# LSTM plus mixture-of-experts kernel: the second expert layer from three f16 products instead of one f32 product, and the copies of routed results on ScalarE

## The chip, the cores and the metric

The kernel runs on one core of a Trainium2 chip. The metric is the device time of one execution in microseconds. Before the change it is 474.87 us, the median of 3 runs (474.56 to 475.65).

## The reference

```python
# x (32,128,128); an LSTM over 128 time steps, 32 rows, width 128
def step(carry, xw_t):                      # xW = x @ Wx + b, all steps
    a = xw_t + prev_h @ Wh                  # 4 gates of 128
    i, f, o = sigmoid(...); g = tanh(...)
    next_c = f * prev_c + i * g
    next_h = o * tanh(next_c)
# then, on all 4096 rows of h:
normed = h * rsqrt(mean(h^2) + 1e-08) * norm_weight
shared = maximum(normed @ sw1 + sb1, 0) @ sw2 + sb2        # 128 -> 512 -> 128
probs = sigmoid(normed @ router_w.T)                       # 8 experts, top 2
w = scores / (sum(scores) + 1e-06)
expert e: maximum(normed @ ew1[e] + eb1[e], 0) @ ew2[e] + eb2[e]
out = x + shared + sum over the two chosen experts of w * expert
```

## The kernel before

The program is written engine by engine, with a semaphore for each dependence. All five engines go through the same numbered steps, 185 of them (`PLAN.end`). Steps 0 to 127 each hold one LSTM step. TensorE adds the products of the last h (12 matmuls of 32 columns, L878), ScalarE takes the tanh of the gates (L521), VectorE forms the cell (L800, L803), ScalarE takes its tanh (L530), and VectorE writes h in a high and a low f16 part (L808 to L811). Every fourth step also turns a group of 128 rows (L892 to L895).

The experts' work is cut into 131 units of 128 rows. 32 units are of the shared expert and 99 are routed; four of them make a quad. `layer1` (L944 to L949) writes a unit's 512 hidden values to a PSUM bank: one bias matmul of 512 columns and, for each of four blocks, three f16 matmuls of 128 columns (high by high, high by low, low by high). ScalarE's `relu` (L516) moves them to SBUF as f32. `layer2` (L962, L964) multiplies them by the second weights in f32: one bias matmul and four f32 matmuls, which the trace records as eight. `PLAN` puts a unit's layer 1 in one step and its layer 2 in the next, so that in a step TensorE has, in this order: the LSTM matmuls, layer 1 of unit u, layer 2 of unit u-1, and the x product of a coming group (L838). 82 units lie in LSTM steps, 24 of them shared and 58 routed. The other 49 follow the last LSTM step, 8 shared and 41 routed.

Which expert a routed unit needs is known only when the kernel runs. TensorE's queue loads a packed word for a quad (L930) and works out an expert number and from it the addresses of weights and biases, in register instructions that stand in the same queue between the matmuls. A shared unit has fixed addresses and none of them. VectorE's `take_eo` adds a shared quad's result to x (L777) or copies a routed quad's to SBUF (L780), from which it is stored, gathered by row (L491) and added with the router's weights (L789, L791). `route` ranks the experts of a chunk of groups, on VectorE, in `compare` and `count` steps (compare at 34, 58, 90, 122 and 130; count at 38, 62, 94, 126 and 133). `prepare` sets up the first layer's f16 parts: nine row maxima (L659), scales (L662 to L675, with one transpose on TensorE, L993), then a high part on ScalarE (L571) and a low part on VectorE (L680) for each of nine experts, in steps 15 to 24. Bias rows are split between them (`PARTS`).

Of the kernel before, what the change touches and what calls it, by code (L numbers as in the profile page):

```python
# [5 lines left out]
I32 = mybir.dt.int32  # L6
BF16 = mybir.dt.bfloat16
F16 = mybir.dt.float16
ALU = mybir.AluOpType
# [19 lines left out]
W1_SCALE = 2.0 ** 14  # L29
X_SCALE = 2.0 ** 9  # L30
# [20 lines left out]
W1_UNITS = 8  # L51
W1_AT = MAX_AT + X + 3
W1_ORDER = [SHARED, *range(E)]
PARTS = [slice(SHARED, SHARED + 1), slice(ROW_B2 + SHARED, ROWS), slice(0, 4), slice(ROW_B2, ROW_B2 + 4), slice(4, 8), slice(ROW_B2 + 4, ROW_B2 + 8)]
PART_AT = [W1_AT, W1_AT + 1, W1_AT + X + 1, W1_AT + X + 2, W1_AT + X + 8, W1_AT + X + 9]
# [160 lines left out]
def adaln_ffn_kernel(nc, x, cond, Wx, Wh, b, nw, rw, sw1, sb1, sw2, sb2, ew1, eb1, ew2, eb2, out):  # L216
    ctx = ExitStack()
    with ctx:
# [17 lines left out]
        w2 = sb("w2", [128, KT, X, 128])  # L236
# [31 lines left out]
        w1_row_max = sb("w1_row_max", [D, X])  # L268
        w1_peak, w1_max, w1_most, w1_top, w1_top_inv = (sb(n, [D, 1]) for n in ("w1_peak", "w1_max", "w1_most", "w1_top", "w1_top_inv"))
        w1_col, bias_unit, z_unit = (sb(n, [D, 1]) for n in ("w1_col", "bias_unit", "z_unit"))  # L270
# [29 lines left out]
        h = [sb(f"h{i}", [128, HID]) for i in range(H_SLOTS)]  # L300
        eo_sb = [sb(f"eo_sb{i}", [128, QU, D]) for i in range(EO_SLOTS)]
        got = [sb(f"got{i}", [128, 2, D]) for i in range(G_SLOTS)]
# [22 lines left out]
        s_w1_max, s_w1_turned, s_w1_unit = sem("w1_max_step"), sem("w1_max_turned"), sem("w1_unit_step")  # L325
        s_w1_hi, s_w1_lo = sem("w1_hi_done"), sem("w1_lo_done")
# [12 lines left out]
        s_z, s_relu, s_l2 = sem("z_done"), sem("relu_done"), sem("layer2_done")  # L339
        s_eo_read = sem("eo_read")  # L340
# [18 lines left out]
        def _(sp):  # L359
# [25 lines left out]
            sp.dma_start(w2[:, :, SHARED, :], sw2.rearrange("(k p) o -> p k o", p=128)).then_inc(s_w2_in, 16)  # L385
            for k in range(KT):
                sp.dma_start(w2[:, k, 0:E, :], ew2[:, k * 128:(k + 1) * 128, :].rearrange("e p o -> p e o")).then_inc(s_w2_in, 16)
# [5 lines left out]
            for s in range(PLAN.end):  # L393
# [4 lines left out]
                if s in PLAN.out_at and not PLAN.out_at[s].shared:  # L398
                    q = PLAN.out_at[s]
                    sp.wait_ge(s_eo_read, q.i + 1)  # L400
# [94 lines left out]
        def _(act):  # L495
# [16 lines left out]
            def relu(q, j):  # L512
                u = q.unit0 + j
                act.wait_ge(s_z, u + 1)
                wait(act, s_l2, u - H_SLOTS + 1)
                nc.scalar.activation(h[u % H_SLOTS][:, :], z_ps[u % Z_SLOTS][:, :], ACT.Relu, scale=z_unit[:, 0:1]).then_inc(s_relu, 1)  # L516

            for s in range(PLAN.end):
# [26 lines left out]
                for j in part_step(s, 0):  # L545
                    part = PARTS[j]
                    act.wait_ge(s_rows_in, 12 * 16)
                    act.wait_ge(s_w1_unit, W1_UNITS)
                    if j > 1:
                        act.wait_ge(s_part[j - 2], PART_STEPS)  # L550
                    if part.start < ROW_B:
                        nc.scalar.mul(b_raw[:, part, :], b_raw[:, part, :], bias_unit[0:96, 0:1]).then_inc(s_part[j], 1)
                    else:
                        nc.scalar.copy(part_hi[j % 2][:, 0:part.stop - part.start, :], b_raw[:, part, :]).then_inc(s_part[j], 2)
                for j in part_step(s, 1):
                    part = PARTS[j]
                    if part.start < ROW_B:
                        act.wait_ge(s_part[j], 1)
                        nc.scalar.copy(part_hi[j % 2][:, 0:part.stop - part.start, :], b_raw[:, part, :]).then_inc(s_part[j], 1)
# [8 lines left out]
                if W1_AT <= s < W1_AT + X:  # L568
                    e = W1_ORDER[s - W1_AT]
                    act.wait_ge(s_w1_unit, W1_UNITS)  # L570
                    nc.scalar.mul(w1[:, 0, :, e, :], w1_raw[:, e, :].rearrange("p (k m) -> p k m", k=KT), w1_col[:, 0:1]).then_inc(s_w1_hi, 1)  # L571

        @block.vector
        def _(dve):
# [66 lines left out]
            w1_max_step = chain(s_w1_max)  # L641
# [378 lines left out]
```

## Time and profile before

| | before |
|---|---|
| median of 3 runs | 474.87 us |
| the profiled execution's own time | 475.01 us |
| its span, first to last instruction | 473.3 us |
| TensorE matmuls busy | 399.7 us, 84% |
| VectorE busy | 239.7 us, 51% |
| ScalarE busy | 206.1 us, 44% |
| mean granted TensorE clock | 0.931 |

The span is what the rows of the trace add up to; 1.7 us of the execution lie around it. The busy time of a matmul is from its start to its modelled end, and matmuls overlap, so that the distance between two starts, not the duration, says what a matmul costs in a row of them.

### The profile page before, as it was taken

To read this page: it belongs to the slowest core of one execution; us is meant where nothing else is said; L and a number is where in the kernel's file an instruction comes from. 1 tells how busy PE (TensorE), PEld (TensorE's weight loads), DVE (VectorE), ACT (ScalarE), POOL (GpSimd) and SP (SyncE) were. 2 spreads that over 40 slices of the span, in tenths; PEclk is the share of its full clock that TensorE was granted. 3 is DMA by queue.
4 is the path that set the end of the run, shared out by engine and by line. 5 is a ranking of instruction groups with operands and counts; after the bars stand their busy time and mean duration, and the time that the engine had idled before them with its cause. 6 is when DMAs were issued, how large, how long until landed. Compare 5 with 4: busy or idle time off the path is not lost.

```text
span 473.3 us, 14213 instructions
## 1 busy us (share of the span) xinstructions
PE 399.7 (84%) x4870; PEld 351.4 (74%) x4870; DVE 239.7 (51%) x1136; ACT 206.1 (44%) x582; POOL 154.6 (33%) x246
## 2 busy tenths in 40 slices
PE   3766686559669999999999999999999999999950
PEld 3544475349448889999987999988878998888840
DVE  5686866684553764455677444664863132001231
ACT  2334766544334455455544455545533332322310
POOL 5000100016610055006701655710057772001751
PEclk9999998558758999999999999999999999999985
DMA  5562360491041235123431323243134446122331
GB/s 176 191 180 87 95 186 1 119 244 47 34 102 24 38 85 103 46 64 80 99 73 40 114 81 85 58 102 46 42 97 117 112 97 135 40 68 64 90 107 28
DMA packets 83707, 42.50 MB, mean 90 GB/s; under 512 B 37779, under 2 KB 80183, under 8 KB 83642
## 3 DMA queue, kind: packets, MB, share of 16 engines
q1 hardware_dynamic: 79258, 32.68, 27.9%
q0 software_dynamic: 4096, 8.40, 6.2%
q8 instruction: 45, 0.74, 0.7%
q10 hardware_dynamic: 288, 0.52, 0.3%
q14 instruction: 20, 0.16, 0.1%
HBM read 11.63 MB, written 21.36 MB: 70 GB/s over the span
## 4 chain that ended last, share of the span: by engine, by line
PE 70%; DVE 14%; ACT 7%; issue 6%; DMA 1%; POOL 1%; POOLq 0%; DVEq 0%; ACTq 0%
PE eo_ps L964 26%; PE gate_ps L878 8%; PE z_ps L947 7%; PE z_ps L944 7%; PE z_ps L949 6%; PE z_ps L948 6%; PE gate_ps L838 4%; ACT gates L521 3%; PE eo_ps L962 3%; DVE uv L800 2%; ACT tanh_c L530 2%; DVE gates L803 2%; DVE h_a L808 2%; PE gate_ps L834 1%; PE misc_ps L892 1%
## 5 line engine op out<-in xcount | busy, mean ns | idle before, releaser
L964 PE MATMUL eo_ps<-w,h 128*128 (+1 forms) x1048 | 148.6, 285 | 0.0
L964 PEld LDWEIGHTS eo_ps<-w,h 128*128 128x128 f32 x1048 | 127.5, 192 | 2.4 <-issue 0.2
L516 ACT ACTIVATE h<-z_ps,z_unit 128x512 f32<-128x512 f32 x131 | 89.6, 684 | 82.4 <-PE z_ps L949 78.5
L947 PE MATMUL z_ps<-x_parts,w 128*128 128x128 f16 x524 | 101.1, 224 | 0.1
L949 PE MATMUL z_ps<-x_parts,w 128*128 128x128 f16 x524 | 101.2, 223 | 0.0
L948 PE MATMUL z_ps<-x_parts,w 128*128 128x128 f16 x524 | 100.2, 222 | 0.0
L521 ACT ACTIVATE gates<-gate_ps,unit 128x128 f32<-128x128 f32 x128 | 47.0, 367 | 88.8 <-PE gate_ps L878 83.0
L491 POOL DMA_INDIRECT got<-eo_sorted,place x64 | 61.3, 957 | 67.3 <-DMA eo_sorted<-eo_sb 45.5
L878 PEld LDWEIGHTS gate_ps<-h_a,wh_parts 128*128 128x128 f16 x1016 | 42.2, 100 | 51.1 <-DVE h_a L808 49.0
L479 POOL DMA_INDIRECT x_sorted<-x_row,place x64 | 62.7, 980 | 52.5 <-DVE place L758 35.2
L878 PE MATMUL gate_ps<-h_a,wh_parts 128*128 128x32 f16 x1016 | 47.1, 181 | 37.6 <-DVE h_a L808 37.6
L800 DVE SCALAR_TENSOR_TENSOR uv<-gates 128x64 f32<-128x64 f32 x128 | 28.8, 225 | 93.7 <-ACT gates L521 92.7
L467 POOL TENSOR_TENSOR sum_eps<-sum_sq,eps_rms 128x1 f32<-128x1 f32 x32 | 6.4, 199 | 185.6 <-ACT square L527 185.5
L838 PE MATMUL gate_ps<-x_t,wx 128*128 128x128 f32 x256 | 63.6, 340 | 0.0
L948 PEld LDWEIGHTS z_ps<-x_parts,w 128*128 (+1 forms) x524 | 52.4, 100 | 14.4 <-issue 1.6
L530 ACT ACTIVATE tanh_c<-gates 128x32 f32<-128x32 f32 x128 | 29.4, 229 | 70.7 <-DVE gates L803 70.4
L944 PE MATMUL z_ps<-picks,bias 96*128 96x512 bf16 x131 | 51.2, 391 | 6.8 <-issue 6.8
L947 PEld LDWEIGHTS z_ps<-x_parts,w 128*128 (+1 forms) x524 | 51.7, 99 | 3.2 <-issue 0.3
L838 PEld LDWEIGHTS gate_ps<-x_t,wx 128*128 128x128 f32 x256 | 51.7, 239 | 1.8
L949 PEld LDWEIGHTS z_ps<-x_parts,w 128*128 (+1 forms) x524 | 51.7, 99 | 1.5
L780 DVE COPY eo_sb<-eo_ps 128x512 f32<-128x512 f32 (+1 forms) x26 | 17.2, 660 | 57.6 <-PE eo_ps L964 57.6
L808 DVE TENSOR_TENSOR h_a<-o_scaled,tanh_c 128x32 f16<-128x32 f32 x128 | 24.8, 193 | 25.6 <-ACT tanh_c L530 24.2
(152 smaller groups left out, 488.7 us busy)
## 6 DMA issues: line engine op xcount, KB each, us to landing
eo_sorted<-eo_sb SPq DMA_DIRECT2D x21, 256.0 KB, 2.4
x_sorted<-zeros SPq DMA_DIRECT2D x3, 1472.0 KB, 7.8
x_all<-in_x_dram SPq DMA_DIRECT2D x32, 64.0 KB
w_raw<-in_L_ffn_ew_dram SPq DMA_DIRECT2D x2, 1024.0 KB, 7.7
w<-in_L_ffn_ew_dram SPq DMA_DIRECT2D x4, 512.0 KB, 7.2
x_rows<-x_row SPq DMA_DIRECT2D x8, 256.0 KB, 2.8
out_dram<-x_all SPq DMA_DIRECT2D x32, 64.0 KB
x_sorted<-zeros SPq DMA_DIRECT2D x1, 1216.0 KB, 11.4
```

The costliest lines, as they stand in the source:

```text
L479: pool.indirect_dma_start(x_sorted[c][:, :], bass.IndirectOffsetOnAxis(place[c][:, w, j:j + 1], 0), x_row[:, g, :, :].rearrange("p k d -> ...
L491: pool.indirect_dma_start(got[g % G_SLOTS][:, w, :], None, eo_sorted[c][:, :], bass.IndirectOffsetOnAxis(place[c][:, w, j:j + 1], 0)).then ...
L516: nc.scalar.activation(h[u % H_SLOTS][:, :], z_ps[u % Z_SLOTS][:, :], ACT.Relu, scale=z_unit[:, 0:1]).then_inc(s_relu, 1)
L521: nc.scalar.activation(gates[s % 2][:, 0:GATES, :], gate_ps[(s // GS) % 2][:, :].rearrange("p (g t n) -> p g t n", g=GATES, n=N)[:, :, s % ...
L530: nc.scalar.activation(tanh_c[:, :], gates[(s + 1) % 2][:, GATES, :], ACT.Tanh, scale=0.5).then_inc(s_tanh_c, 1)
L838: nc.tensor.matmul(gate_ps[g % 2][:, k * 128:(k + 1) * 128], wx[:, k * D:(k + 1) * D], x_t[g % 2][:, :], start=False, stop=False, skip_gro ...
L878: last = nc.tensor.matmul(bank[:, c0:c0 + N], wh_parts[:, w, k * D:(k + 1) * D], state[:, cols], start=False, stop=(s % GS == GS - 1), ski ...
L944: nc.tensor.matmul(z[:, :], bias[:, e, :], picks[:, :, :].rearrange("p k c -> p (k c)"), start=True, stop=False, skip_group_check=True)
L947: nc.tensor.matmul(out_k, w1[:, 0, k, e, :], parts[:, 0, cols], start=False, stop=False, skip_group_check=True)
L948: nc.tensor.matmul(out_k, w1[:, 0, k, e, :], parts[:, 1, cols], start=False, stop=False, skip_group_check=True)
L949: last = nc.tensor.matmul(out_k, w1[:, 1, k, e, :], parts[:, 0, cols], start=False, stop=(k == KT - 1), skip_group_check=True)
L964: last = nc.tensor.matmul(eo, h[u % H_SLOTS][:, k * 128:(k + 1) * 128], w2[:, k, e, :], start=False, stop=(k == KT - 1), skip_group_check= ...
```

## The change

The second layer's weights are held as a high and a low f16 part too, and the hidden values leave layer 1 as two f16 parts, `h_hi` (ScalarE) and `h_lo` (VectorE, a new operation for each unit, 128x512 out of PSUM). Layer 2 makes three f16 matmuls for each of four blocks. Units of the scales differ, so results are multiplied by `eo_unit` when they leave PSUM. The copy of a routed quad's result is ScalarE's, in the step in which it was VectorE's. The second weights come as nine transfers into buffers not yet in use; there are nine more maxima and two more for the biases, one longer chain of scales, and 18 splits in place of nine, which start at step 27 in place of 15. The first shared quad therefore has its layer 1 from step 34 on in place of 23. Every other quad keeps its steps.

```diff
-W1_UNITS = 8
-W1_AT = MAX_AT + X + 3
+UNITS_AT = MAX_AT + 2 * X + 3
+SCALES = 16
+SPLIT_AT = UNITS_AT + 3
+SPLITS = [(0, SHARED), (1, SHARED), *((0, e) for e in range(E)), *((1, e) for e in range(E))]
-PART_AT = [W1_AT, W1_AT + 1, W1_AT + X + 1, W1_AT + X + 2, W1_AT + X + 8, W1_AT + X + 9]
+PART_AT = [SPLIT_AT, SPLIT_AT + 1, SPLIT_AT + 12, SPLIT_AT + 13, SPLIT_AT + 19, SPLIT_AT + 20]
...
-        quads = [Quad(max(GS * QU * (q + 1) + 4, W1_AT + 4), None, QU * q, QU) for q in range(G // QU)]
+        quads = [Quad(max(GS * QU * (q + 1) + 4, SPLIT_AT + 4), None, QU * q, QU) for q in range(G // QU)]
...
-        w2 = sb("w2", [128, KT, X, 128])
+        w2 = sb("w2", [128, 2, KT, X, 128], F16)
...
-                nc.scalar.activation(h[u % H_SLOTS][:, :], z_ps[u % Z_SLOTS][:, :], ACT.Relu, scale=z_unit[:, 0:1]).then_inc(s_relu, 1)
+                nc.scalar.activation(h_hi[u % H_SLOTS][:, :], z_ps[u % Z_SLOTS][:, :], ACT.Relu).then_inc(s_relu, 1)
+
+            def take_eo(q):
+                act.wait_ge(s_l2, q.unit0 + q.units)
+                slot = q.r % EO_SLOTS
+                wait(act, s_eo_out[slot], 16 * PLAN.stores_before(slot, q.r))
+                nc.scalar.mul(eo_sb[slot][:, 0:q.units, :], eo_ps[q.i % 2][:, 0:q.units * 128].rearrange("p (u d) -> p u d", d=D),
+                              eo_unit[:, 0:1]).then_inc(s_taken, 1)
...
+                if s in PLAN.out_at and not PLAN.out_at[s].shared:
+                    take_eo(PLAN.out_at[s])
...
+            def h_low(q, j):
+                u = q.unit0 + j
+                dve.wait_ge(s_relu, u + 1)
+                nc.vector.scalar_tensor_tensor(h_lo[u % H_SLOTS][:, :], z_ps[u % Z_SLOTS][:, :], 0.0, h_hi[u % H_SLOTS][:, :],
+                                               ALU.max, ALU.subtract).then_inc(s_h_lo, 1)
...
-                if s in PLAN.out_at:
-                    take_eo(PLAN.out_at[s])
+                if s in PLAN.unit_at:
+                    h_low(*PLAN.unit_at[s])
+                if s in PLAN.out_at and PLAN.out_at[s].shared:
+                    add_shared(PLAN.out_at[s])
                 for c in range(NC):
                     route(c, s)
...
-                wait(pe, s_relu, u - Z_SLOTS + 1)
+                wait(pe, s_h_lo, u - Z_SLOTS + 1)
...
-                pe.wait_ge(s_relu, u + 1)
+                pe.wait_ge(s_h_lo, u + 1)
...
+                hi, lo = h_hi[u % H_SLOTS], h_lo[u % H_SLOTS]
                 for k in range(KT):
-                    last = nc.tensor.matmul(eo, h[u % H_SLOTS][:, k * 128:(k + 1) * 128], w2[:, k, e, :], start=False, stop=(k == KT - 1),
-                                            skip_group_check=True)
+                    cols = slice(k * 128, (k + 1) * 128)
+                    nc.tensor.matmul(eo, hi[:, cols], w2[:, 0, k, e, :], start=False, stop=False, skip_group_check=True)
+                    nc.tensor.matmul(eo, hi[:, cols], w2[:, 1, k, e, :], start=False, stop=False, skip_group_check=True)
+                    last = nc.tensor.matmul(eo, lo[:, cols], w2[:, 0, k, e, :], start=False, stop=(k == KT - 1), skip_group_check=True)
```

How the change moves instructions is seen at two places. The first is TensorE's queue in layer 2 of a routed unit after the last LSTM step. ISA and REGISTER_ALU are the register instructions, and an f32 matmul is one row here and two in the trace. Before:

```order
L962 ISA [waits relu_done]
L962 MATMUL eo_ps<-bias,picks 128x128
L964 ISA
L964 MATMUL eo_ps<-w,h 128x128
L964 ISA
L964 MATMUL eo_ps<-w,h 128x128
```

And now, for the same stretch:

```order
L1021 ISA [waits h_lo_done]
L1021 MATMUL eo_ps<-bias,picks 128x128
L1025 REGISTER_ALU
L1025 MATMUL eo_ps<-w,h_hi 128x128
L1026 REGISTER_ALU
L1026 MATMUL eo_ps<-w,h_hi 128x128
L1027 MATMUL eo_ps<-w,h_lo 128x128
L1025 REGISTER_ALU
```

A block of layer 2 has one register instruction and one f32 matmul before, and two register instructions and three f16 matmuls now. Over the program that is 396 register instructions on L964 before and 792 on L1025 and L1026 now; those of layer 1 are the same in number.

The second place is VectorE at step 90, the compare step of the third chunk, from the end of its LSTM work to the next step's first operation. Before:

```order
L811 TENSOR_TENSOR h_b<-hs,h_a 128x32 [waits hs_done]
L780 COPY eo_sb<-eo_ps 128x512 [waits eo_dma0,layer2_done]
L707 TENSOR_TENSOR above<-probs 128x512 [waits consts,probs_done]
L708 TENSOR_TENSOR equal<-probs 128x512
L710 TENSOR_TENSOR equal<-equal,before 128x512 [waits route_step]
```

And now:

```order
L864 TENSOR_TENSOR h_b<-hs,h_a 128x32 [waits hs_done]
L826 SCALAR_TENSOR_TENSOR h_lo<-z_ps,h_hi 128x512 [waits relu_done]
L758 TENSOR_TENSOR above<-probs 128x512 [waits consts,probs_done]
L759 TENSOR_TENSOR equal<-probs 128x512
L761 TENSOR_TENSOR equal<-equal,before 128x512 [waits route_step]
```

The copy has gone to ScalarE and `h_lo` stands in its place. Such an operation stands in every step with a unit, while a copy stood in one of four, and it waits for ScalarE's relu of the same step.

## Rows read from the trace of the kernel before

**Rows 1.** The page: busy time of engines, then costliest groups (line, count, busy us, mean ns).

```profile
PE 399.7 (84%) x4870; PEld 351.4 (74%) x4870; DVE 239.7 (51%) x1136; ACT 206.1 (44%) x582; POOL 154.6 (33%) x246
```

**Rows 2.** One line's instructions (L944, a unit's first), eight shared units after the LSTM.

```profile
L944 PE MATMUL z_ps<-picks,bias x8: 381/381/382, 365.0 to 378.3; 96*128 96x512 bf16 x8
```

**Rows 3.** The same line over 28 routed units; PEldq is TensorE's queue, its register instructions.

```profile
L944 PE MATMUL z_ps<-picks,bias x28: 381/381/388, 387.9 to 448.1; 96*128 96x512 bf16 x28
L944 PEldq ALU_OP  x47: 36/36/36, 389.6 to 447.9; - x47
L944 PEldq FUSED_REGOPS  x27: 51/51/51, 389.8 to 448.0; - x27
```

**Rows 4.** Register instructions of the other lines in that stretch, 387.8 to 448.2 us.

```profile
L947 PEldq FUSED_REGOPS  x81: 46/46/46, 388.2 to 446.3; - x81
L947 PEldq ALU_OP  x28: 36/36/36, 387.9 to 448.2; - x28
...
L949 PEldq FUSED_REGOPS  x108: 46/46/51, 388.0 to 446.4; - x108
...
L962 PEldq FUSED_REGOPS  x27: 60/60/60, 389.0 to 446.5; - x27
...
L964 PEldq FUSED_REGOPS  x108: 37/40/42, 389.1 to 447.1; - x108
```

**Rows 5.** Timeline of TensorE over a routed unit with its queue ahead (start us, us).

```profile
401.83 0.22 PE L948 MATMUL z_ps<-x_parts,w 128*128 128x128 f16 x1
401.88 0.22 PE L949 MATMUL z_ps<-x_parts,w 128*128 128x128 f16 x1
402.19 1.15 PE L964 MATMUL eo_ps<-w,h 128*128 x8
403.19 0.38 PE L944 MATMUL z_ps<-picks,bias 96*128 96x512 bf16 x1
```

**Rows 6.** The same timeline at the first unit of the next quad.

```profile
405.63 0.39 PE L944 MATMUL z_ps<-picks,bias 96*128 96x512 bf16 x1 [0.22 <-issue]
406.26 0.23 PE L947 MATMUL z_ps<-x_parts,w 128*128 128x128 f16 x1
406.50 0.23 PE L947 MATMUL z_ps<-x_parts,w 128*128 128x128 f16 x1
406.77 0.23 PE L962 MATMUL eo_ps<-bias,picks 96*128 x1
```

**Rows 7.** L930 over 413 to 416 us: a quad's word is loaded and unpacked.

```profile
L930 PEldq TENSOR_LOAD <-experts x1: 303/303/303, 413.7 to 413.7; - x1
```

**Rows 8.** L944 over 413 to 416.3 us: the first unit's own register instructions.

```profile
L944 PEldq ALU_OP  x3: 36/36/36, 414.4 to 416.3; - x3
```

**Rows 9.** L521 (one per LSTM step): steps 54 to 77, 77 to 85, 85 to 104.

```profile
L521 ACT ACTIVATE gates<-gate_ps,unit x24: 367/368/369, 139.7 to 206.8; 128x128 f32<-128x128 f32 x24
...
L521 ACT ACTIVATE gates<-gate_ps,unit x9: 367/368/369, 206.8 to 227.3; 128x128 f32<-128x128 f32 x9
...
L521 ACT ACTIVATE gates<-gate_ps,unit x20: 367/368/369, 227.3 to 283.2; 128x128 f32<-128x128 f32 x20
```

**Rows 10.** The 512-wide operations of ScalarE and VectorE (min/median/max ns).

```profile
L516 ACT ACTIVATE h<-z_ps,z_unit x131: 669/687/690, 64.4 to 453.7; 128x512 f32<-128x512 f32 x131
L680 DVE SCALAR_TENSOR_TENSOR w<-w_raw,w_col,w x9: 741/744/747, 49.0 to 67.4; 128x512 f16<-128x512 f32 x9
```

**Rows 11.** Timeline at compare steps 34 and 35: VectorE holds up the next LSTM step.

```profile
93.50 0.22 DVE L800 SCALAR_TENSOR_TENSOR uv<-gates 128x64 f32<-128x64 f32 x1
93.98 0.23 ACT L530 ACTIVATE tanh_c<-gates 128x32 f32<-128x32 f32 x1 [2.23 <-DVE gates L803]
```

**Rows 12.** L659 over its nine steps; timeline at step 12, the transpose of the maxima.

```profile
L659 DVE TENSOR_REDUCE w_row_max<-w_raw x9: 675/678/679, 20.7 to 37.1; 128x1 f32<-128x512 f32 x9
...
40.53 0.37 ACT L521 ACTIVATE gates<-gate_ps,unit 128x128 f32<-128x128 f32 x1 [1.85 <-PE gate_ps L878]
```

**Rows 13.** Busy time in stretches: engines (x instructions), granted clock, DMA share, GB/s.

```profile
388.00:448.00 60.00, 58.58 (x594) 51.09 (x593) 9.38 (x21) 18.56 (x27) 13.89 (x15) 1.00 0.33 80
```

More of the change, by code:

```diff
@@ L299, in adaln_ffn_kernel, with w2_raw @@
         x_parts = [sb(f"x_parts{i}", [128, 2, QU * 128], F16) for i in range(XT_SLOTS)]
-        h = [sb(f"h{i}", [128, HID]) for i in range(H_SLOTS)]
+        h_hi = [sb(f"h_hi{i}", [128, HID], F16) for i in range(H_SLOTS)]
+        h_lo = [sb(f"h_lo{i}", [128, HID], F16) for i in range(H_SLOTS)]
         eo_sb = [sb(f"eo_sb{i}", [128, QU, D]) for i in range(EO_SLOTS)]
-        got = [sb(f"got{i}", [128, 2, D]) for i in range(G_SLOTS)]
+        got_all = sb("got_all", [128, G_SLOTS, 2, D])
+        got = [got_all[:, i, :, :] for i in range(G_SLOTS)]
+        def w2_raw(e):
+            if e < 4:
+                return hs[:, (T // 2) * N + e * HID:(T // 2) * N + (e + 1) * HID]
+            if e < 6:
+                return eo_sb[e - 4][:, :, :].rearrange("p u d -> p (u d)")
+            if e < SHARED:
+                return got_all[:, 2 * (e - 6):2 * (e - 5), :, :].rearrange("p s w d -> p (s w d)")
+            return above[:, :, :, :].rearrange("p g e f -> p (g e f)")[:, 0:HID]
         gate_ps = [ps(f"gate_ps{i}") for i in range(2)]
@@ L640, in _ @@
             rw_step = chain(s_rw)
[L641 to L642 removed]
+            scale_step = chain(s_scales)
+            most_step = chain(s_most)
             def prepare(s):
@@ new lines, in prepare @@
+                if MAX_AT + X <= s < MAX_AT + 2 * X:
+                    e = s - MAX_AT - X
+                    dve.wait_ge(s_w2_in, X * 16)
+                    nc.vector.tensor_reduce(row_maxes[:, 1, e:e + 1], w2_raw(e), AX.X, ALU.max, apply_absolute_value=True).then_inc(s_max, 1)
+                for half in range(2):
+                    if s == MAX_AT + 2 * X + half:
+                        dve.wait_ge(s_rows_in, 12 * 16)
+                        rows = b_raw[:, 5 * half:5 + 4 * half, :].rearrange("p e m -> p (e m)")
+                        nc.vector.tensor_reduce(b_row_max[:, half:half + 1], rows, AX.X, ALU.max, apply_absolute_value=True).then_inc(s_max, 1)
@@ L954, in layer2 @@
                 if u == 0:
-                    pe.wait_ge(s_w2_in, 5 * 16)
+                    pe.wait_ge(s_split_lo, 2)
                     pe.wait_ge(s_part[1], PART_STEPS)
-                pe.wait_ge(s_relu, u + 1)
+                pe.wait_ge(s_h_lo, u + 1)
                 if j == 0:
-                    wait(pe, s_eo_read, q.i - 1)
+                    p = PLAN.quads[q.i - 2] if q.i > 1 else None
+                    if p is not None and p.shared:
+                        pe.wait_ge(s_shared, p.s + 1)
+                    elif p is not None:
+                        pe.wait_ge(s_taken, p.r + 1)
                 e = live[u]
```

146 lines of the change are left out of this document (81 added, 65 removed).

## Prediction

> **What bounds the kernel now.** I read the page first. TensorE is busy for 84% of the span and no other engine for more than 51% [rows 1]; that invites "fewer TensorE cycles, less time". So I asked next what a unit costs after the last LSTM step, where nothing but the experts' work is left, from the starts of L944, the first matmul of each unit. Eight shared units start within 365.0 to 378.3 us, seven distances of 1.90 us [rows 2]. Twenty-eight routed units start within 387.9 to 448.1 us, 27 distances of 2.23 us [rows 3]. Both kinds give the matrix engine exactly the same matmuls. The 0.33 us between them must come from what only a routed unit has, the register instructions.
>
> The timeline shows how. Where the queue is ahead of the array, f16 matmuls start 0.055 us apart and the eight f32 matmuls of L964 take from 402.19 to 403.19, 1.0 us with the bias start around it [rows 5]. At the first unit of the next quad the queue is behind, "issue" stands ahead of L944, and the groups of three matmuls of layer 1 start 0.24 us apart (406.26, 406.50) where three times 0.055 would be 0.17 [rows 6]. There the array waits for TensorE's queue. How dear is a register instruction? From 387.9 to 448.2 us there are 47 + 27 on L944 [rows 3] and 81 + 28 + 108 + 27 + 108 on the other lines [rows 4], 426 in all. Seven loads of a quad's word take 0.7 us each, from 413.7 [rows 7] to the first of L944 at 414.4 [rows 8]. So (60.2 - 4.9) / 426 = 0.130 us for one, with the matmuls that it lets through. The pitch in rows 6 has two of them in 0.24 us, 0.12 us each. The instructions' own durations are 36 to 60 ns; the rest is the distance to the next. It is the same 0.12 us whether one or two matmuls follow: on L947 two follow, on L949 one, and the pitch in rows 6 holds one of each.
>
> The routed units are thus already bound by the queue: 426 / 28 = 15.2 register instructions a unit and a quarter of a load make 15.2 x 0.130 + 0.18 = 2.16 us, near the 2.23 us measured. The f32 matmuls of layer 2 are where the queue catches up, since four register instructions (0.5 us) feed 0.9 us of the array.
>
> In the LSTM steps the same unit shares the queue with 12 small matmuls. Steps 54 to 76, all routed, take (206.8 - 139.7) / 23 = 2.92 us each, steps 85 to 103 take 55.9 / 19 = 2.94, and the shared steps 77 to 84 take 20.5 / 8 = 2.56 [rows 9]. A last reading is at the compare steps, where VectorE holds up everything (tanh of the cell idle for 2.23 us) [rows 11].
>
> **The change, part by part.**
>
> *Array time of layer 2.* Eight f32 matmuls, at 1.0 us less 0.1 us for the bias rows, say 0.90 us, become twelve f16 matmuls at 0.055 us, 0.67 us: 0.23 us less a unit. Layer 1 already has this very form, so the price is from rows [rows 5]. The Trainium skill, "TensorE: Matmul & The Clock Gate", section "Back-to-back issue gap", gives about 81 ns a matmul for a stream of weight loads and matmuls of 128 columns. By that the twelve would be an estimated 0.97 us and a shared unit would gain nothing. The trace differs from it here, with 55 ns in layer 1.
>
> *Queue time of layer 2.* A routed unit gets four more register instructions, 396 over the program. At 0.115 us (a little under the pitch of rows 6, since the new ones are the kind of 36 ns and those of layer 1 last 46) to 0.130 us it is 0.46 to 0.52 us more a routed unit. This is the term that decides, because a shorter array time can't be had while the queue is late. A routed unit after the LSTM goes from 2.23 to 2.69 to 2.75 us. There are 41: 41 x 0.49 = 20 us, less about 1 us since the queue enters the stretch ahead, **+19 us**. Bounds: 41 x 0.115 x 4 x 0.8 = 15, if a fifth of it is hidden, and 22.
>
> *Shared units after the LSTM*, 8 of them: 8 x (-0.23), and a little back since layer 2 now waits for relu and `h_lo` in turn, 0.69 + 0.74 us [rows 10], after a layer 1 that ends 1.6 us earlier. **-1.5 us.**
>
> *Routed LSTM steps*, 58. The queue then needs 2.7 us for the unit plus what the LSTM step itself takes in it (at least 0.1 us, my estimate from the 0.12 us pitch: one semaphore wait). That is 2.85 us against the 2.92 to 2.94 measured [rows 9]. The means are close, but the steps are not alike: those under 2.85 are drawn up to it and those over it (compare, count, rows, first of a quad) have other limits. So between 0 and 58 x 0.52 = 30 us. On top comes VectorE: `h_lo` costs 0.74 us by the like operation L680 [rows 10] and waits for relu. In an ordinary step it hides. VectorE has a gap at the end of a step: nine maxima of 0.68 us lie in steps that are 16.4 / 8 = 2.05 us apart [rows 12], which is a step with nothing in it. Relu ends while TensorE is in layer 2, and the next gates can't come before that and 0.37 us of tanh. In compare and count steps it can't hide, since VectorE is the bound [rows 11]: some three steps a chunk, less the 0.69 us copy that left VectorE in one of them, 0.7 x 2 x 4 = 5 us. I take 7 + 5 = **+12 us**. If nothing covers `h_lo`, it costs 0.7 us in each of 82 steps.
>
> *Shared LSTM steps* from 77 on, 16, at 2.56 us: the array's 0.23 us each is 3.7; I take **-2 us**, as the first to be late next is VectorE's `h_lo`, 2.7 us after the gates by the durations of rows 10.
>
> *Copies to ScalarE.* Twenty-six of about 0.7 us. ScalarE is 44% busy [rows 1], the copy comes behind relu in a step whose layer 2 was done the step before, and after the LSTM nothing waits for it but a store. At the very end there is no relu ahead of it. Nothing, or 17 x 0.2 = 3 us if gates wait behind it; that lies in the range.
>
> *Set-up*, steps 3 to 47. Eleven more maxima fit in VectorE's gap of a step. Three transposes and four chained operations stand where one and two stood; the wait for the gates there was 1.85 us [rows 12], and grows by 0.7. The scales have thirteen further operations in a chain for six before, at 0.2 us: +1. Nine more splits of 0.72 and 0.74 us [rows 10] partly fit: +1. The first shared quad moves from steps 23 to 26, where it had VectorE to itself, to 34 to 37, onto the compare of the first chunk, and the second has splits beside it: +3. Sum **+6 us**, bounds 0 and 13. The nine weight transfers carry the bytes of the five they replace, past the same x loads on SP's queue, and their maxima come after those of the first layer's.
>
> **Sum**, against the profiled execution, 473.3 us of span and 475.0 us in all, 0.1 us over the median: 475 + 6 + 12 - 2 + 19 - 1.5 = **508 us**.
>
> **The rivals.**
>
> *A. The array decides, and it gets faster* (the other side). The register instructions would have to overlap in layer 2, or hide behind what the queue has ahead. Then 131 units x 0.23 = 30 us go, less 6 of set-up and 5 of VectorE: 456 us. For it stands the 84% of rows 1; against it that shared and routed units with equal matmuls differ by 0.33 us. It decides only if a register instruction in layer 2 costs under about 0.06 us, half of what it costs in layer 1. Chance 0.08.
>
> *B. VectorE's `h_lo` becomes the bound in the LSTM steps.* It waits for relu and stands ahead of the next step's uv. If it takes 0.5 us of each of 82 steps, it adds 41 in place of the 5 and part of the 7 above: 508 + 33 = 541 us. Against it, routed steps are slow enough to hide it. Chance 0.12.
>
> *C. The queue's price is partly covered*, so that it cancels the array's gain: a unit costs the same, and set-up and VectorE alone show, 475 + 6 + 5 = 486 us; with less of those, the time is unchanged. Chance 0.10, of which 0.03 within 0.2%.
>
> *D. The clock falls.* In the routed stretch the array is now fed for 12 x 0.055 x 2 + 0.3 = 1.6 of 2.7 us; before, it was busy 58.58 of 60 us by the profile at a granted clock of 1.00 [rows 13]. At the lower level, 1.2 GHz, a unit's array time doubles to 3.2 us, 0.5 over the queue's: 41 x 0.5 = 20 us, 528 us. The 1.6 us of work are spread evenly over the 2.7, with no long gap. Chance 0.05; the forecast has 0.65.
>
> **How the numbers follow.** The likeliest case is the sum, 508 us. With the bounds of its terms it runs from 488 to 525; that leaves out A, B, and the halves of C and D, about 0.2 in all, so I give 488 to 525. No change of under 0.2% can be told from none here. Slower 0.89, same 0.03, faster 0.08.
>
> **What would show it.** Right: routed units after the LSTM 2.7 us apart, shared ones 1.67 to 1.75; "issue" ahead of TensorE's rows in most routed units; 792 register instructions on the two layer 2 lines, each some 0.115 us from the next; f16 triples of layer 2 at 0.23 us, not 0.17. TensorE's busy share falls while the span grows. The compare steps have `h_lo` behind their gates. Wrong: routed units under 2.2 us (A), or LSTM steps of 3.4 us with VectorE idle ahead of `h_lo` (B), or a granted clock of 0.5 after 350 us (D).

## The result, and the profile after

The changed kernel takes 504.43 us (median of 4 runs, 503.97 to 504.87) against 475.26 us for the kernel before in the same comparison: a ratio of 1.062, 95% interval 1.060 to 1.064. It is slower by 29 us; the forecast was 508 us. The profiled execution has a span of 502.0 us and took 503.97 us.

The page first, in the lines that answer to [rows 1], then three lines of what waited for what (waiting line, releaser, us in all, times, longest):

```profile
PE 411.4 (82%) x5396; PEld 343.1 (68%) x5396; DVE 322.7 (64%) x1271; ACT 213.8 (43%) x620; POOL 154.8 (31%) x246
```

```profile
DVE h_lo L826 <- ACT h_hi L535: 78.8, 62, 2.5
DVE uv L853 <- ACT gates L547: 36.7, 61, 2.3
...
PE z_ps L999 <- DVE h_lo L826: 12.0, 19, 0.8
```

TensorE's busy share falls from 84 to 82% while the span grows, and VectorE's goes from 51 to 64%. The reader should not take the 82% for a full engine: a matmul counts from its start to its modelled end, 0.22 us, and in a row of them they start as little as 0.055 us apart, so the array seems busy although it starts little.

The distances between units after the last LSTM step, from the first matmul of each (L999 now; the answers to [rows 2] and [rows 3]):

```profile
L999 PE MATMUL z_ps<-picks,bias x8: 376/381/381, 379.6 to 390.9; 96*128 96x512 bf16 x8
...
L999 PE MATMUL z_ps<-picks,bias x28: 387/387/388, 402.5 to 474.9; 96*128 96x512 bf16 x28
```

Shared units come 1.62 us apart, seven distances in 11.3 us (1.90 before), routed ones 72.4 / 27 = 2.68 us (2.23 before). The same change made one kind faster and the other slower. The register instructions in the stretch of 28 routed units, the answer to [rows 4]:

```profile
L999 PEldq ALU_OP  x47: 36/36/36, 404.7 to 474.7; - x47
L999 PEldq FUSED_REGOPS  x28: 46/46/46, 402.4 to 474.8; - x28
...
L1002 PEldq FUSED_REGOPS  x81: 46/46/46, 402.8 to 472.6; - x81
L1002 PEldq ALU_OP  x28: 36/36/36, 402.5 to 474.9; - x28
...
L1004 PEldq FUSED_REGOPS  x108: 46/46/46, 402.6 to 472.7; - x108
...
L1021 PEldq FUSED_REGOPS  x27: 60/60/60, 403.6 to 472.8; - x27
...
L1025 PEldq ALU_OP  x108: 32/32/32, 403.7 to 473.7; - x108
...
L1026 PEldq ALU_OP  x108: 32/32/32, 403.8 to 473.8; - x108
```

That is 535, and (72.4 - 7 x 0.7) / 535 = 0.126 us for each, against 0.130 before. On the timeline of TensorE (start us, us) the array waits for its queue inside layer 2, which it did only in layer 1 before [rows 6]:

```profile
427.60 0.23 PE L1021 MATMUL eo_ps<-bias,picks 96*128 x1
427.71 0.22 PE L1025 MATMUL eo_ps<-w,h_hi 128*128 x1
427.82 0.22 PE L1026 MATMUL eo_ps<-w,h_hi 128*128 x1
427.88 0.22 PE L1027 MATMUL eo_ps<-w,h_lo 128*128 x1
427.95 0.22 PE L1025 MATMUL eo_ps<-w,h_hi 128*128 x1
428.06 0.22 PE L1026 MATMUL eo_ps<-w,h_hi 128*128 x1
428.12 0.22 PE L1027 MATMUL eo_ps<-w,h_lo 128*128 x1
```

L1025 and L1026 each come after a register instruction: L1026 starts 0.11 us after L1025, and L1025 0.07 us after the L1027 ahead of it. L1027 takes the address that was worked out for L1025, has no register instruction of its own, and starts 0.055 us after L1026. So it is the register instruction that costs the time here, and not that a matmul takes its address from a register. Three f16 products take 0.23 us so, where the array alone would need 0.17 and one f32 product took 0.22.

The LSTM steps (the answer to [rows 9]) and the granted clock (to [rows 13]):

```profile
L547 ACT ACTIVATE gates<-gate_ps,unit x24: 367/367/388, 143.7 to 215.3; 128x128 f32<-128x128 f32 x24
...
L547 ACT ACTIVATE gates<-gate_ps,unit x9: 367/367/368, 215.3 to 233.9; 128x128 f32<-128x128 f32 x9
...
L547 ACT ACTIVATE gates<-gate_ps,unit x20: 367/367/368, 233.9 to 292.5; 128x128 f32<-128x128 f32 x20
```

```profile
403.00:475.00 72.00, 65.48 (x700) 51.25 (x698) 21.97 (x37) 20.05 (x34) 11.82 (x13) 1.00 0.25 62
```

From such rows the 28.7 us between the spans fall into these stretches, which follow each other without overlap:

| stretch | before, us | after, us | difference | forecast |
|---|---|---|---|---|
| start to step 54 (set-up) | 139.7 | 143.7 | +4.0 | +6 |
| 58 routed LSTM steps (54-76, 85-103, 112-127) | 168.8 | 179.9 | +11.1 | +12 |
| 16 shared LSTM steps (77-84, 104-111) | 40.9 | 37.7 | -3.2 | -2 |
| 41 routed units after the LSTM, and the end | 108.7 | 127.5 | +18.8 | +19 |
| 8 shared units after the LSTM | 15.2 | 13.2 | -1.9 | -1.5 |

The first stretch did not run at one clock. These rows, the kernel before first, have the granted clock third from the end:

```profile
12.80:139.70 126.90, 87.19 (x1009) 68.99 (x1007) 86.00 (x424) 62.77 (x211) 25.74 (x42) 0.82 0.42 117
12.80:143.70 130.90, 87.42 (x1042) 67.42 (x1041) 104.68 (x462) 67.84 (x224) 26.36 (x42) 0.91 0.42 114
```

It was 0.82 before and 0.91 after, so that the +4.0 us holds both the set-up's added work and whatever the higher clock gave back; the runs do not part the two. It is also a sum of two signs: up to step 34 the changed kernel is 2.7 us ahead (86.6 for 89.3 us), as its splits and its first shared quad come later (2.2 of this is there by step 23), and from there to step 54 it loses 6.7.

### The profile page after: what moved, and what is told of

The parts are those of the page before. It is cut to its first block, busy times and chain, and to the rows that moved or that the text cites. A ratio compares the mean times of both kernels' runs of the same rounds, so it can differ in the third digit from the quotient of the medians.

```text
span 502.0 us, 15836 instructions
## 1 busy us (share of the span) xinstructions
PE 411.4 (82%) x5396; PEld 343.1 (68%) x5396; DVE 322.7 (64%) x1271; ACT 213.8 (43%) x620; POOL 154.8 (31%) x246
## 4 chain that ended last, share of the span: by engine, by line
PE 49%; DVE 26%; ACT 10%; issue 8%; DMA 3%; POOL 2%; POOLq 0%; DVEq 0%; ACTq 0%
PE eo_ps L1026 7%; PE z_ps L1002 6%; PE z_ps L999 6%; PE gate_ps L933 6%; PE z_ps L1004 5%; PE eo_ps L1025 4%; PE z_ps L1003 4%; DVE h_lo L826 4%; PE eo_ps L1027 4%; ACT tanh_c L556 3%; DVE uv L853 3%; PE gate_ps L893 3%; DVE gates L856 3%; ACT gates L547 3%; DVE h_a L861 3%
## 5 line engine op out<-in xcount | busy, mean ns | idle before, releaser
L826 DVE SCALAR_TENSOR_TENSOR h_lo<-z_ps,h_hi 128x512 f16<-128x512 f32 x131 | 90.5, 691 | 79.5 <-ACT h_hi L535 78.8
L535 ACT ACTIVATE h_hi<-z_ps 128x512 f16<-128x512 f32 x131 | 77.5, 592 | 95.7 <-PE z_ps L1004 95.0
L1027 PE MATMUL eo_ps<-w,h_lo 128*128 (+1 forms) x524 | 108.8, 219 | 0.0
L1026 PE MATMUL eo_ps<-w,h_hi 128*128 (+1 forms) x524 | 108.5, 219 | 0.3
L1025 PE MATMUL eo_ps<-w,h_hi 128*128 (+1 forms) x524 | 108.3, 219 | 0.1
L1002 PE MATMUL z_ps<-x_parts,w 128*128 128x128 f16 x524 | 106.0, 225 | 0.1
L1004 PE MATMUL z_ps<-x_parts,w 128*128 128x128 f16 x524 | 106.1, 225 | 0.0
L1003 PE MATMUL z_ps<-x_parts,w 128*128 128x128 f16 x524 | 104.4, 222 | 0.0
L510 POOL DMA_INDIRECT got_all<-eo_sorted,place x64 | 61.1, 954 | 84.1 <-DMA eo_sorted<-eo_sb 63.5
L547 ACT ACTIVATE gates<-gate_ps,unit 128x128 f32<-128x128 f32 x128 | 46.8, 366 | 78.6 <-PE gate_ps L933 73.3
L893 PE MATMUL gate_ps<-x_t,wx 128*128 128x128 f32 x256 | 67.3, 355 | 0.0
L999 PE MATMUL z_ps<-picks,bias 96*128 96x512 bf16 x131 | 51.5, 393 | 16.2 <-DVE h_lo L826 12.0
L1026 PEld LDWEIGHTS eo_ps<-w,h_hi 128*128 128x128 f16 x524 | 50.8, 97 | 8.9 <-issue 1.0
L1002 PEld LDWEIGHTS z_ps<-x_parts,w 128*128 (+1 forms) x524 | 51.5, 98 | 5.9 <-issue 0.5
L1004 PEld LDWEIGHTS z_ps<-x_parts,w 128*128 (+1 forms) x524 | 51.6, 99 | 3.3 <-issue 0.3
```

What stands on the lines that cost most here:

```text
L535: nc.scalar.activation(h_hi[u % H_SLOTS][:, :], z_ps[u % Z_SLOTS][:, :], ACT.Relu).then_inc(s_relu, 1)
L826: nc.vector.scalar_tensor_tensor(h_lo[u % H_SLOTS][:, :], z_ps[u % Z_SLOTS][:, :], 0.0, h_hi[u % H_SLOTS][:, :], ALU.max, ALU.subtract).th ...
L893: nc.tensor.matmul(gate_ps[g % 2][:, k * 128:(k + 1) * 128], wx[:, k * D:(k + 1) * D], x_t[g % 2][:, :], start=False, stop=False, skip_gro ...
L999: nc.tensor.matmul(z[:, :], bias[:, e, :], picks[:, :, :].rearrange("p k c -> p (k c)"), start=True, stop=False, skip_group_check=True)
L1002: nc.tensor.matmul(out_k, w1[:, 0, k, e, :], parts[:, 0, cols], start=False, stop=False, skip_group_check=True)
L1003: nc.tensor.matmul(out_k, w1[:, 0, k, e, :], parts[:, 1, cols], start=False, stop=False, skip_group_check=True)
```

## The experiments

Each kernel differs from the changed one or the one before by what its diff shows. "After the LSTM" gives the distance of routed units there (the mean of 24 distances, units 101 to 125), "routed steps" the sum over the 58 of the table. Several kernels leave part of the reference's work out, and serve to price it only: with an address fixed, routed units take weights of the shared expert; without the low part, the third product repeats the high one.

| run | us | ratio to before (95%) | routed units after the LSTM | routed steps, us |
|---|---|---|---|---|
| before (medians of four comparisons) | 474.9 to 475.6 | | 2.24 | 168.8 |
| changed | 504.4 | 1.062 (1.060-1.064) | 2.68 | 179.9 |
| low weights' address fixed | 485.3 | 1.022 (1.019-1.024) | 2.27 | 175.1 |
| all layer 2 addresses fixed | 475.8 | 1.002 (1.000-1.003) | 1.94 | 173.4 |
| before, address fixed | 461.1 | 0.970 (0.967-0.972) | 1.90 | 167.4 |
| no low part | 490.5 | 1.033 (1.031-1.034) | 2.68 | 170.9 |
| no low part, low address fixed | 464.2 | 0.978 (0.976-0.980) | 2.21 | 163.1 |
| before, with low part | 491.9 | 1.036 (1.034-1.037) | 2.26 | 181.1 |

**The queue: addresses made fixed.** The first takes only the address of the low weights out of the registers:

```diff
-                    nc.tensor.matmul(eo, hi[:, cols], w2[:, 1, k, e, :], start=False, stop=False, skip_group_check=True)
+                    nc.tensor.matmul(eo, hi[:, cols], w2[:, 1, k, SHARED, :], start=False, stop=False, skip_group_check=True)
```

> The changed kernel, in which the product with the low weights of layer 2 reads the shared expert's weights at a fixed address for routed units too (so routed results lack their own low weights). 396 register instructions fewer, every matmul the same. If TensorE's queue bounds the routed units: a routed unit after the LSTM goes from 2.67 us to 2.67 - 4 x 0.1125 = 2.22 us, and the time falls by 18 us there and some 5 us in the LSTM steps, to about 481 us. If the array, or the wait for the low part of the hidden values, bounds them: 2.67 us and 504 us as before, since neither is touched.

485.3 us, 19 less. The 25 routed units from 395.6 to 450.0 us are 2.27 us apart:

```profile
L999 PE MATMUL z_ps<-picks,bias x25: 381/387/388, 395.6 to 450.0; 96*128 96x512 bf16 x25
```

No matmul and no wait was changed, so the array and the wait for `h_lo` are ruled out as the bound of routed units after the LSTM. Four register instructions are 0.41 us there, 0.10 each. The second fixes all three:

```diff
-                    nc.tensor.matmul(eo, hi[:, cols], w2[:, 0, k, e, :], start=False, stop=False, skip_group_check=True)
-                    nc.tensor.matmul(eo, hi[:, cols], w2[:, 1, k, e, :], start=False, stop=False, skip_group_check=True)
-                    last = nc.tensor.matmul(eo, lo[:, cols], w2[:, 0, k, e, :], start=False, stop=(k == KT - 1), skip_group_check=True)
+                    nc.tensor.matmul(eo, hi[:, cols], w2[:, 0, k, SHARED, :], start=False, stop=False, skip_group_check=True)
+                    nc.tensor.matmul(eo, hi[:, cols], w2[:, 1, k, SHARED, :], start=False, stop=False, skip_group_check=True)
+                    last = nc.tensor.matmul(eo, lo[:, cols], w2[:, 0, k, SHARED, :], start=False, stop=(k == KT - 1), skip_group_check=True)
```

> The changed kernel with all three products of layer 2 on the shared expert's weights at fixed addresses (routed results are of the wrong expert). 792 register instructions fewer, same matmuls. Queue theory: it needs 2.67 - 8 x 0.1125 = 1.77 us for a routed unit, the array 1.62, so routed units come 1.8 us apart; 41 x 0.9 = 36 us go after the LSTM and some 12 in its steps: about 457 us. Array theory: 504 us.

475.8 us: it missed by 19 us. The stretch after the LSTM is 23 us shorter than in the changed kernel, not 36, and the routed LSTM steps are 6.5 us shorter, not 12; against the first of the two runs they hardly move (175.1 and 173.4). With the queue out of the way another wait ends last, as its timeline shows ahead of layer 2:

```profile
394.81 0.35 DVE L842 SCALAR_TENSOR_TENSOR x_all<-got_all,share,x_all 128x128 f32<-128x128 f32 x1 [2.38 <-DMA got_all<-eo_sorted,place]
395.46 0.68 DVE L826 SCALAR_TENSOR_TENSOR h_lo<-z_ps,h_hi 128x512 f16<-128x512 f32 x1
396.31 0.23 PE L1021 MATMUL eo_ps<-bias,picks 96*128 x1 [1.29 <-DVE h_lo L826]
...
402.52 0.23 PE L1021 MATMUL eo_ps<-bias,picks 96*128 x1 [0.47 <-DVE h_lo L826]
```

VectorE's final additions (L842) wait 2.38 us for a gather, the low part stands behind them in the program, and TensorE waits for the low part. Two of the 24 distances that make the 1.94 us, 3.3 and 2.9 us long, lie at such places; the other 22 are 1.84 us in the mean, near the 1.8 expected.

The third is the f32 kernel with the same edit, `w2[:, k, SHARED, :]` in place of `w2[:, k, e, :]`.

> The kernel before, with its f32 layer 2 on the shared expert's weights at fixed addresses (routed results are of the wrong expert). 396 register instructions fewer, same matmuls. Queue theory: the queue needs 2.23 - 4 x 0.115 = 1.77 us and the array 1.90, so that routed units after the LSTM come 1.90 us apart like shared ones: 13 us less there and 5 in the LSTM steps, about 457 us. If the array bounded the kernel before: 475 us. Beside the run with all addresses fixed it shows what f16 in place of f32 is worth without the queue.

461.1 us, and routed units 1.90 us apart (384.4 to 429.8, 24 distances) like shared ones:

```profile
L944 PE MATMUL z_ps<-picks,bias x25: 381/381/382, 384.4 to 429.8; 96*128 96x512 bf16 x25
```

So the kernel before was bound by its queue too, for 0.34 us of each routed unit, and with fixed addresses the f32 layer 2 beats the f16 one by 15 us. Between the two profiled executions lie 12.5 us: 4.7 in the set-up, 6.0 in routed LSTM steps and 4.9 after the LSTM, less 3.1 in shared LSTM steps. Most of this is VectorE's part, which I had priced too low; the next runs take it by itself.

**VectorE's low part.** First added to the kernel before (with copies on ScalarE), then taken from the changed one.

```diff
+                nc.vector.scalar_tensor_tensor(h_lo[u % H_SLOTS][:, :], z_ps[u % Z_SLOTS][:, :], 0.0, h[u % H_SLOTS][:, :],
+                                               ALU.max, ALU.subtract).then_inc(s_h_lo, 1)
...
-                wait(pe, s_relu, u - Z_SLOTS + 1)
+                wait(pe, s_h_lo, u - Z_SLOTS + 1)
...
-                pe.wait_ge(s_relu, u + 1)
+                pe.wait_ge(s_h_lo, u + 1)
```

> The kernel before with copies on ScalarE, f32 layer 2 and its four register instructions, and in addition the operation on VectorE for each unit that the change brings (here unused), with TensorE's two waits on it in place of relu. It prices VectorE's part alone, against the run with copies on ScalarE. By the runs with fixed addresses, in which routed LSTM steps stayed 6 us over those of the f32 kernel with a fixed address, although their array time is less, it should be 8 to 15 us, nearly all of it in LSTM steps: about 484 us. If the operation hides: 474 us.

491.9 us, 15.1 over the run with copies on ScalarE (476.8, below). It was to be 8 to 15, at the top of that; my "about 484" was low by 8. Routed steps go from 169.9 to 181.1 us, and the other 4.0 us lie after the LSTM (124.0 and 128.0), where I had expected next to nothing. In the other direction:

```diff
-                    last = nc.tensor.matmul(eo, lo[:, cols], w2[:, 0, k, e, :], start=False, stop=(k == KT - 1), skip_group_check=True)
+                    last = nc.tensor.matmul(eo, hi[:, cols], w2[:, 0, k, e, :], start=False, stop=(k == KT - 1), skip_group_check=True)
...
-                if s in PLAN.unit_at:
-                    h_low(*PLAN.unit_at[s])
```

> The changed kernel without the low part of the hidden values: the operation on VectorE is left out, the third product reads the high part again, and TensorE waits for relu. Its queue and array have the same instructions. What it saves is VectorE's share in the changed kernel. The operation alone added 15 us to the f32 kernel; here the queue covers part of it, so I expect 8 to 11 us less, about 495 us, all of it in LSTM steps, and routed units after the LSTM 2.67 us apart as before. If VectorE's share were as large as in the f32 kernel: 489 us.

490.5 us, 14 less, more than expected. The distance of routed units after the LSTM does not move (389.8 to 454.0, again 2.68 us):

```profile
L997 PE MATMUL z_ps<-picks,bias x25: 387/387/388, 389.8 to 454.0; 96*128 96x512 bf16 x25
```

This settles a reading that could mislead. Ahead of a unit's first matmul in the routed stretch, the profile of the changed kernel (first line) puts TensorE's idle time down to `h_lo`, and hardly any to "issue". Without `h_lo` the idle time is the same, and now it is "issue":

```profile
L999 PE MATMUL z_ps<-picks,bias 96*128 96x512 bf16 x27 | 10.5, 387 | 6.3 <-DVE h_lo L826 5.1 <-issue 0.2
L997 PE MATMUL z_ps<-picks,bias 96*128 96x512 bf16 x24 | 9.3, 387 | 6.1 <-issue 5.2
```

Of the 14 us, 9.0 are in routed LSTM steps, 2.8 in steps 23 to 53 and the rest in small parts. The starts of L547 say in which steps. Steps 58 to 63 hold the routing of the first chunk, from compare to the step behind count; steps 64 to 76 hold next to none of it. The changed kernel first, then the one without the low part:

```profile
L547 ACT ACTIVATE gates<-gate_ps,unit x7: 367/367/388, 155.5 to 176.8; 128x128 f32<-128x128 f32 x7
L547 ACT ACTIVATE gates<-gate_ps,unit x7: 367/367/368, 153.5 to 171.9; 128x128 f32<-128x128 f32 x7
...
L547 ACT ACTIVATE gates<-gate_ps,unit x14: 367/367/368, 176.8 to 215.3; 128x128 f32<-128x128 f32 x14
L547 ACT ACTIVATE gates<-gate_ps,unit x14: 367/367/368, 171.9 to 210.3; 128x128 f32<-128x128 f32 x14
```

The first six steps take 21.3 and 18.4 us, the thirteen others 38.5 and 38.4. The same count over all 58 routed LSTM steps, from the starts of all gates, gives this price of the low part in us:

| steps | in the changed kernel | in the kernel before |
|---|---|---|
| 18 around the routing (58-63, 90-95, 122-127) | 7.4 | 8.5 |
| 10 at the final additions (85-89, 112-116) | 2.4 | 2.3 |
| the other 30 | -0.8 | 0.4 |

So in an ordinary step the low part is hidden, and where VectorE has the routing or the final additions to do as well, it is not. Step 62, a count step of the changed kernel, shows how:

```profile
170.67 0.69 DVE L826 SCALAR_TENSOR_TENSOR h_lo<-z_ps,h_hi 128x512 f16<-128x512 f32 x1 [0.86 <-ACT h_hi L535]
172.99 0.25 DVE L809 TENSOR_REDUCE place<-picked 128x12 int32<-128x96 f32 x1
173.63 0.23 ACT L556 ACTIVATE tanh_c<-gates 128x32 f32<-128x32 f32 x1 [1.43 <-DVE gates L856]
```

VectorE waits 0.86 us for relu, makes the low part, goes through the routing's chain to L809, and only then forms the next step's cell, for which ScalarE is idle 1.43 us. Both costs out:

> The same, and in addition the low weights at the fixed address of the shared expert, so that 396 register instructions are out too. Both suspected costs are then away and the array keeps its 0.27 us gain. Routed units after the LSTM 2.23 us apart; 495 less the 19 us that the fixed address brought on its own and some 3 more in LSTM steps, which no longer have VectorE as their cover: 472 us. If the two costs hide each other fully in LSTM steps, each is worth more only when the other is gone: down to 468 us.

464.2 us, 8 better than expected. Alone, the fixed address brought 19 us and the missing low part 14; together they bring 40, not 33. In routed LSTM steps they cover each other in part: 4.8 and 9.0 us alone, 16.8 together. So they do after the LSTM: 14.5 and 1.4 alone, 19.5 together. This kernel has exactly the number of register instructions of the kernel before, and it is 11 us faster than it. That is what the f16 layer 2 is worth when neither its further register instructions nor VectorE's low part are paid for. Its routed units after the LSTM are still at the queue's pace, 2.21 us.

**The low part behind the routing.** The same call, moved.

```diff
-                if s in PLAN.unit_at:
-                    h_low(*PLAN.unit_at[s])
...
                 if s in PLAN.final:
                     final(PLAN.final[s])
+                if s in PLAN.unit_at:
+                    h_low(*PLAN.unit_at[s])
```

> The changed kernel with VectorE's low part of the hidden values behind the routing and the final additions of the same step, not ahead of them. The work is the same; only the wait for relu no longer holds up the routing. If that wait is what compare and count steps pay beside the 0.69 us itself: 3 to 6 us less, about 500 us. If only the 0.69 us counts: 504 us. After the LSTM the low part then comes behind the final additions, which makes layer 2 late only if the queue were not the bound.

501.1 us, ratio 1.054 (1.053-1.056): 3.4 us less than the changed kernel. In the profiled executions the 18 steps around the routing give back 3.7 us, half of the low part's price there, and the stretch after the LSTM grows by 2.2 (142.9 for 140.7), where the low part now stands behind the final additions of its own step. What the other half of the price in the routing's steps consists of, this run does not show.

**The copies.** In the changed kernel, the call moves from ScalarE's steps (first line) to VectorE's, ahead of the routing:

```diff
-                if s in PLAN.out_at and not PLAN.out_at[s].shared:
-                    take_eo(PLAN.out_at[s])
...
+                if s in PLAN.out_at and not PLAN.out_at[s].shared:
+                    take_eo(PLAN.out_at[s])
```

> The changed kernel with the scaled copies of routed results back on VectorE, behind the low part of the hidden values and ahead of the routing. After the LSTM nothing changes by any theory. In the LSTM steps VectorE gets 0.7 us in 17 steps; where it is the bound, in one compare or count step a chunk and a few more, that shows: 504 to 510 us, I expect 507. If the copies hold up ScalarE's tanh of the gates instead, it gets faster than 504 us.

508.8 us, ratio 1.071 (1.068-1.073), as expected: beside the low parts the copies are better on ScalarE. In the kernel before, the opposite edit:

> The kernel before with nothing changed but the copies of routed results, on ScalarE behind relu in the same step. After the LSTM nothing waits for them. In the LSTM steps VectorE loses 17 copies of 0.68 us; the run with copies back on VectorE showed 4 us in the changed kernel, where VectorE also has the low parts. If VectorE is the bound only in compare and count steps before the change, about one copy a chunk counts: 1 to 3 us less, 473 us. If ScalarE's tanh is held up by them: 476 to 478 us.

476.8 us, ratio 1.0037 (1.0022-1.0051): slower, where I expected a gain. Two timelines of ScalarE from step 60 to step 61, the kernel before first, show the loss:

```profile
158.05 0.37 ACT L521 ACTIVATE gates<-gate_ps,unit 128x128 f32<-128x128 f32 x1 [0.68 <-PE gate_ps L878]
...
161.02 0.37 ACT L521 ACTIVATE gates<-gate_ps,unit 128x128 f32<-128x128 f32 x1 [0.61 <-PE gate_ps L878]
```

```profile
157.84 0.58 ACT L522 COPY eo_sb<-eo_ps 128x512 f32<-128x512 f32 x1
...
158.78 0.37 ACT L527 ACTIVATE gates<-gate_ps,unit 128x128 f32<-128x128 f32 x1 [0.19 <-PE gate_ps L882]
...
162.24 0.37 ACT L527 ACTIVATE gates<-gate_ps,unit 128x128 f32<-128x128 f32 x1 [1.28 <-PE gate_ps L882]
```

The step behind a copy takes 3.46 us for 2.97. Steps 54 to 76 took 69.2 us for 67.1. By the plan, five of the first chunk's six copies, unlike the later ones, fall just ahead of a step that also turns a row group; that this is the reason was not tried by itself. Steps 85 to 103 took 54.6 for 55.9. So I left the first chunk's copies on VectorE:

> The kernel before with copies of routed results on ScalarE for all chunks but the first, whose copies stay on VectorE. With all of them on ScalarE the steps that follow a copy of the first chunk took 0.45 us more (they also turn a row group, with ScalarE's square in the chain), 2.1 us over steps 54 to 76, and steps 85 to 103 took 1.3 us less. Mixed, only the gain should be left: 475 - 1 = 474 us, 473 to 475.

474.9 us, ratio 0.9987 (0.9974-1.0000). The profile shows the parts as expected (67.2 and 54.6 us), but the whole can't be told from no change.

**f16 where the addresses are fixed.** Shared units get the three products and the low part, routed units keep f32:

```diff
+                    if q.shared:
+                        nc.tensor.matmul(eo, hi[:, cols], w2[:, 0, k, :], start=False, stop=False, skip_group_check=True)
+                        nc.tensor.matmul(eo, hi[:, cols], w2[:, 1, k, :], start=False, stop=False, skip_group_check=True)
+                        last = nc.tensor.matmul(eo, lo[:, cols], w2[:, 0, k, :], start=False, stop=(k == KT - 1), skip_group_check=True)
+                    else:
+                        last = nc.tensor.matmul(eo, h_f[u % H_SLOTS][:, cols], w2_f[:, k, e, :], start=False, stop=(k == KT - 1),
+                                                skip_group_check=True)
```

> Three f16 products in layer 2 for the shared expert's 32 units only, whose addresses are fixed; the 99 routed units keep the f32 layer 2 of the kernel before, with four register instructions and no low part. Copies on ScalarE. One second-layer split more in place of nine. Queue theory: shared LSTM steps from 77 on give 3.2 us, shared units after the LSTM 1.9, routed units stay at 2.23 us, the set-up costs 0 to 2, the copies give 1 to 3: about 470 us, faster than both. If the queue weren't the reason, f16 on 32 units of 131 would bring a quarter of what it brought on all, 7 us more: 482 us.

474.3 us, ratio 0.9987 (0.9972-1.0002), 2.5 us under the one with copies on ScalarE but 4 over what I expected. With the copies mixed as well:

> Three f16 products for the shared expert only, f32 for the routed ones, and copies on ScalarE for all chunks but the first. From the run with all copies on ScalarE, 474.3 us, 2.1 us of the first chunk go: 472 us, faster than before by 0.6%. If the copies don't matter: 474 us.

473.0 us, ratio 0.9962 (0.9947-0.9977). It is 0.4% faster than the kernel before and 31 us under the changed one, and of the kernels that compute all of the reference it is the fastest. Shared units after the LSTM are at 11.6 / 7 = 1.66 us (the first distance still holds the f32 layer 2 of the routed unit ahead) and routed ones at 54.2 / 24 = 2.26:

```profile
L1032 PE MATMUL z_ps<-picks,bias x25: 381/382/388, 383.8 to 438.0; 96*128 96x512 bf16 x25
L1032 PE MATMUL z_ps<-picks,bias x8: 381/382/382, 362.2 to 373.8; 96*128 96x512 bf16 x8
```

## Why the prediction was right, and where its terms were off

- **The bound.** "The array waits for TensorE's queue" held, and was shown on both kernels by fixed addresses: same matmuls, 0.41 and 0.34 us less for a routed unit.
- **Its working.** The 2.16 us "near the 2.23 us measured" was no test: the 0.130 us in it is that very stretch divided by its instructions. What spoke for the queue ahead of the result were the 0.33 us between shared and routed units and the pitch of rows 6, and the fixed addresses bore it out. The sign "issue ahead of TensorE's rows in most routed units" did not come, as the profile names `h_lo` there; the run without `h_lo` shows why that name can't be taken as the cause.
- **Queue time of layer 2.** Forecast 0.46 to 0.52 us a routed unit; the two kernels differ by 0.44, and taking the instructions out gave 0.41. The new ones last 32 ns, less than any in [rows 4], and start 113 ns apart. For 41 units 0.44 us make 18.0; the stretch grew by 18.8 against a term of +19, and 1.2 us of it are the low part's, by the run without it. So the instruction was priced a little too high, and VectorE's part in this stretch, put at nothing, made up for it.
- **Array time.** Forecast -0.23 us a unit from matmuls 0.055 us apart; shared units gave -0.28 after the LSTM and -0.20 in the 16 shared LSTM steps. Both terms for shared units were a little small (-3.5 forecast, -5.1 measured), since the low part costs only 0.5 us in the shared LSTM steps from 77 on, by the run without it. The Trainium skill's 81 ns a matmul ("TensorE: Matmul & The Clock Gate", "Back-to-back issue gap") doesn't hold in these streams: 0.055 us in layer 1 and in the shared units' layer 2.
- **Routed LSTM steps.** The term was right in sum (+12 and +11.1) and wrong in its parts, "7 + 5", so that the agreement is luck. Against the kernel before, the 18 steps around the routing grew by 6.6 us, the 10 at the final additions by 2.6, and the other 30 by 1.9. "In an ordinary step it hides" held. What failed is the price where VectorE is the bound, 5 us from "some three steps a chunk": the low part is worth 9.0 us in the changed kernel and 11.2 in the kernel before, and the final additions were left out of the count. The queue's 7 us had nothing behind it but bounds of 0 and 30, and is too high: the second half of the register instructions is worth 4.8 us, 3.9 of them in the 30 ordinary steps.
- **Copies to ScalarE.** "Nothing, or 3 us" held: +2 us in the kernel before, at the place named (gates waiting behind it), but -4 us beside the low parts, which I had not seen. The 17 copies in LSTM steps are 14 by the plan.
- **Set-up.** +6 forecast, +4.0 measured, at a higher granted clock than before; 2.8 of it are the low parts of the two first shared quads.
- **The rivals.** A would have needed register instructions under 0.06 us; they are twice that. B's mechanism is real, at about a third of its price, and only in the steps named above. C would have left routed units as they were; they take 0.44 us more. D did not come: granted clock 1.00 from 403 to 475 us. Its sign, a clock of 0.5 after 350 us, did show for 3.4 us soon after the last LSTM step, at a cost that no run here prices, and at the very end in both kernels:

```profile
362.80:366.20 3.40, 3.40 (x31) 3.12 (x31) 0.95 (x2) 1.03 (x3) 2.79 (x3) 0.50 0.11 39
```

- **The range.** 488 to 525 is not what "the bounds of its terms" make. With 13 for the set-up, 30 and 5 for the routed steps and 22 for the queue the upper end is over 540. The result lies near the sum, and does not test the range.

What stays open is how the low part's price in the steps around the routing divides over the wait for relu, its own 0.69 us and what stands behind it. Moving the operation behind the routing gave 3.4 us; the remainder was not taken apart.

## What to carry to other kernels

Compare units with the same matmuls and different addressing before counting array time. Where addresses come from registers, each different one costs the queue about 0.11 to 0.13 us here, as much as two 128-column f16 matmuls, so that three cheap products with two addresses cost more than one dear product with one. And a low part is no free by-product: it is one more 0.7 us operation and one more link between relu and the next layer. Here it was free in ordinary steps and cost 0.4 us in the mean in each step around the routing, and more once the queue was out of the way. So count the steps in which the engine that gets the work is the bound, before and behind the ones that come to mind first.

## What the runs showed of the hardware

The distance from one register instruction to the next in TensorE's queue does not depend on the one or two matmuls that stand between, as the prediction had read it from layer 1. In the routed stretch after the LSTM it is 113 ns from L1025's to L1026's, with one matmul between, and 113 ns from L1026's to L1025's, with two (medians). In layer 1, whose instructions last 46 ns for these 32, it is 124 ns from L1002's to L1004's and as much from L1004's to L1002's.

What I had not expected is that two costs on different engines, 19 and 14 us when taken away singly, brought 40 together.
